# Half of a second adjacency load issued from ScalarE's queue instead of SyncE's, in a two-layer graph network

## The diff under test

The load of `adj_quad` is split by destination partitions. SyncE issues groups 0 and 1 where it issued all four before. ScalarE issues groups 2 and 3 one tile later, right behind its slope pass. Each half has semaphores of its own, and the transpose waits for both. The last load (step 63) is issued whole by SyncE.

```diff
-        quad_in = [sem(f"quad_in{r}") for r in range(QUAD)]
+        quad_lower_in = [sem(f"quad_lower_in{r}") for r in range(QUAD)]
+        quad_upper_in = [sem(f"quad_upper_in{r}") for r in range(QUAD)]
...
+        def load_quad(eng, m, groups, landed):
+            if m >= QUAD:
+                eng.wait_ge(adjt_ready, m - QUAD + 1)
+            j, c = m // T, m % T
+            first = c % HT * QN + c // HT * P
+            for q in groups:
+                eng.dma_start(adj_quad[q * S:(q + 1) * S, m % QUAD],
+                              adj[j, first:first + P, q * QN:(q + 1) * QN]
+                              .rearrange("(b r) k -> r b k", r=S)).then_inc(landed[m % QUAD], 16)
...
         @block.sync
...
-            def load_quad(m):
-                j, c = m // T, m % T
-                first = c % HT * QN + c // HT * P
-                for q in (0, 2, 1, 3):
-                    sp.dma_start(adj_quad[q * S:(q + 1) * S, m % QUAD],
-                                 adj[j, first:first + P, q * QN:(q + 1) * QN]
-                                 .rearrange("(b r) k -> r b k", r=S)).then_inc(quad_in[m % QUAD], 16)
...
-            load_quad(0)
+            load_quad(sp, 0, (0, 1), quad_lower_in)
...
                     if k in (2, 3):
-                        load_quad(k - 1)
+                        load_quad(sp, k - 1, (0, 1), quad_lower_in)
                     for m in turns[k] if k < B * T else ():
                         if m + QUAD < B * T:
-                            sp.wait_ge(adjt_ready, m + 1)
-                            load_quad(m + QUAD)
+                            load_quad(sp, m + QUAD, (0, 1), quad_lower_in)
+                            if m + QUAD == B * T - 1:
+                                load_quad(sp, m + QUAD, (2, 3), quad_upper_in)
...
         @block.scalar
...
+            def upper_quads(k):
+                if k in (1, 2, 3):
+                    load_quad(act, k - 1, (2, 3), quad_upper_in)
+                for m in turns[k - 1] if k > 0 else ():
+                    if m + QUAD < B * T - 1:
+                        load_quad(act, m + QUAD, (2, 3), quad_upper_in)
...
                 leaky(0, i)
+                upper_quads(i)
...
                     leaky(j, i)
+                    upper_quads(j * T + i)
...
             def transpose_adj(m):
-                dve.wait_ge(quad_in[m % QUAD], (m // QUAD + 1) * Q * 16)
+                dve.wait_ge(quad_lower_in[m % QUAD], (m // QUAD + 1) * 2 * 16)
+                dve.wait_ge(quad_upper_in[m % QUAD], (m // QUAD + 1) * 2 * 16)
```

## The computation

```
# x: 8 x 1024 x 128, adj: 8 x 1024 x 1024, all float32; B=8 batches
def L0(x, adj, W_a, bias):
    Xp = x @ W_a
    A = Xp @ Xp^T;  mag = norm(A, axis=2);  A = A / (mag * mag^T)
    e = where(A >= 0, A, -0.2 * A)
    att = softmax(where(adj > 0, e, -9e15), axis=2)
    return elu(att @ x + bias)
def L1(x, adj, weight, bias):
    return adj @ (x @ weight) + bias
x = layernorm(x + L0(x, adj));  out = layernorm(x + L1(x, adj))
```

## The kernel as it stood

| | |
|---|---|
| median of 3 | 454.54 us (453.62 to 454.72) |
| profiled execution | 456.91 us, span 455.1 us |
| PE (matmul) busy | 412.3 us, 91% |
| DVE busy | 382.1 us, 84% |
| ACT busy | 249.7 us, 55% |
| POOL busy | 104.1 us, 23% |
| chain that ended last | PE 57%, DVE 27%, ACT 6%, issue 6%, DMA 1% |
| SyncE's DMA queue (q1) | 87.92 MB, 80.0% of 16 engines' span |

### Its profile

The page is one execution under the profiler, slowest core; times in us unless marked ns, Lnnn a source line. Parts: engine busy times, 40 slices in busy tenths (PEclk is TensorE's granted clock), DMA queues, the critical chain, the costliest instruction groups (busy, mean ns, idle before and its releaser), DMA issues.

```text
span 455.1 us, 13560 instructions
## 1 busy us (share of the span) xinstructions
PE 412.3 (91%) x5585; PEld 324.7 (71%) x5585; DVE 382.1 (84%) x856; ACT 249.7 (55%) x410; POOL 104.1 (23%) x161
## 2 busy tenths in 40 slices
PE   8698898899989999799988999899999999979972
PEld 7587786867967697767966588776978577657631
DVE  1478899988899998998898988997899979988823
ACT  2285655664546664566547655476646645426242
POOL 0202011311014411260112510252112710132162
PEclk9798999999999999999999999999999999989987
DMA  6959269995897769996999969997698559951311
GB/s 191 233 190 248 90 170 243 248 252 158 222 245 210 213 177 263 239 239 177 239 233 220 204 178 263 254 231 180 198 249 219 187 152 223 244 128 48 95 46 46
DMA packets 90749, 89.24 MB, mean 196 GB/s; under 512 B 8256, under 2 KB 82496, under 8 KB 90688
## 3 DMA queue, kind: packets, MB, share of 16 engines
q1 hardware_dynamic: 89712, 87.92, 80.0%
q10 hardware_dynamic: 976, 0.46, 0.4%
HBM read 84.15 MB, written 4.19 MB: 194 GB/s over the span
## 4 chain that ended last, share of the span: by engine, by line
PE 57%; DVE 27%; ACT 6%; issue 6%; POOL 1%; DMA 1%; SPq 0%; DVEq 0%; POOLq 0%
PE h_ps L399 17%; PE bank_u L413 15%; DVE masked L784 6%; DVE p_t L794 6%; DVE adj_t L805 5%; PE s_ps L369 3%; PE s_ps L376 3%; PE s_ps L375 3%; ACT score L571 3%; PE s_ps L379 3%; PE bank_e L320 2%; DVE masked L778 2%; PE bank_e L350 2%; DVE h L846 2%; PE bank_e L413 2%
## 5 line engine op out<-in xcount | busy, mean ns | idle before, releaser
L575 ACT ACTIVATE masked<-masked,neg_max 128x1024 f32<-128x1024 f32 x64 | 73.6, 1150 | 80.5 <-DVE neg_max L784 80.5
L399 PE MATMUL h_ps<-x_rep,p_t 32*128 32x129 f32 x3072 | 100.6, 276 | 7.2 <-issue 7.2
L413 PE MATMUL bank_u<-adj_t,x 128*128 128x512 f32 x224 | 102.1, 603 | 3.7 <-ACT x L598 3.4
L784 DVE CUSTOM_DVE_ANT_0 masked<-score,masked 128x1024 f32<-128x1024 f32 x64 | 80.0, 1250 | 29.2 <-ACT score L571 28.6
L399 PEld LDWEIGHTS h_ps<-x_rep,p_t 32*128 32x128 f32 x3072 | 92.4, 188 | 16.9 <-issue 15.5
L571 ACT ACTIVATE score<-s_ps 128x1024 f32<-128x1024 f32 x64 | 65.4, 1022 | 56.9 <-PE s_ps L379 44.0
L805 DVE STREAM_TRANSPOSE adj_t<-adj_quad 128x1024 f32<-128x1024 f32 x64 | 78.1, 1228 | 1.9 <-DMA adj_quad<-in_adj_dram 1.7
L794 DVE STREAM_TRANSPOSE p_t<-masked 128x1024 f32<-128x1024 f32 x64 | 77.7, 1214 | 0.6
L413 PEld LDWEIGHTS bank_u<-adj_t,x 128*128 128x128 f32 x224 | 41.7, 194 | 49.2 <-issue 44.4
L712 POOL TENSOR_SCALAR var_eps<-mv 128x4 f32<-128x4 f32 x32 | 9.5, 297 | 210.3 <-DVE mv L835 210.0
L778 DVE TENSOR_SCALAR masked<-adj_nat 128x1024 f32<-128x1024 f32 x64 | 44.0, 688 | 7.1 <-DMA adj_nat<-in_adj_dram 2.4
(11 more groups left out here) (100 smaller groups left out, 516.6 us busy)
## 6 DMA issues: line engine op xcount, KB each, us to landing
adj_nat<-in_adj_dram SPq DMA_DIRECT2D x64, 512.0 KB, 6.7
adj_quad<-in_adj_dram SPq DMA_DIRECT2D x256, 128.0 KB, 4.2
x_rep<-in_x_dram SPq DMA_DIRECT2D x96, 128.0 KB, 4.8
x_nat<-in_x_dram SPq DMA_DIRECT2D x30, 128.0 KB, 5.0
out_dram<-z SPq DMA_DIRECT2D x56, 64.0 KB, 1.8
out_dram<-x1b SPq DMA_DIRECT2D x6, 64.0 KB, 1.7
x_nat<-in_x_dram ACTq DMA_DIRECT2D x2, 128.0 KB, 3.2
b_sb<-in_L_gnn_bias_dram SPq DMA_DIRECT2D x2, 64.0 KB, 5.7
```

The lines of the kernel that those rows point to most:

```text
L399: mm = pe.matmul(h_ps[:, a, 0:F + 1], p_t[group, half, (a + s) % Q * T + t, :], rows_x, start=(c == 0), stop=(c == C - 1))
L413: mm = pe.matmul(dst[:], x1[:, m, :], adj_t[:, (j * 2 + half) % RING, m, :], start=(m == 0), stop=(m == T - 1))
L575: nc.scalar.activation(masked[:, i % 2], masked[:, i % 2], ACT.Exp, scale=-1.0, bias=neg_max[:, j % 2, i:i + 1]).then_inc(exp_ready, 1)
L784: nc.vector.tensor_tensor_reduce(masked[:, i % 2], score[:, kept(i)], masked[:, i % 2], -1.0, TOP, ALU.add, ALU.min, neg_max[:, j % 2, i:i ...
```

## Expected

With bytes and arithmetic unchanged, the prediction weighed waits on the chain and ScalarE's slack: about 0.5 us gained from SyncE against +0.5 us at batch openings, about zero in sum, so 454.6 us, range 451.5 to 458.5.

## Measured

Change in run time: +1.1%.

| | before | changed |
|---|---|---|
| median, 20 executions each | 454.46 us | 459.35 us |
| ratio, 95% interval | | 1.0106 (1.0076 to 1.0137) |
| profiled execution | 456.91 us, span 455.1 us | 462.86 us, span 461.0 us |
| second profile | span 453.7 us | span 459.0 us |
| chain: PE, DVE, issue, ACT | 57%, 27%, 6%, 6% | 52%, 29%, 8%, 7% |

The change costs 4.9 us. The ratio is of the fast executions alone, those within 1.5% of the fastest of their kernel, while the medians are of all 20, one of 2312.98 us before included. The first profiled execution of each kernel lies above its median, by 2.5 and 3.5 us.

A forecast was written before the change was run, and what follows sets the result against it.

The forecast's parts named there:

- the sum is about zero: Whole kernel: about 0.5 us won by lighter SyncE issue against +0.5 us lost at batch openings.
- a lighter SyncE queue: VectorE's waits for adj_quad and adj_nat: at most 4.1 us returned over the span, about 0.5 us counted.
- loads as harmless once they land in time for their reader: Upper halves, asked for a tile later: still more than a tile against 4.2 us to landing.
- 0.86 us of issue per tile goes into ScalarE's stream: Behind ScalarE's slope pass: two moved issues per tile, about 0.86 us, against 1.6 us average idle there.
- The opening tile: Batch-opening tile, no ScalarE slack: four issues of 1.7 us, VectorE waits about 1.1 us, mostly regained; +0.5 us over eight batches.
- The counter-case: ScalarE's issues under full DMA load: up to 1.67 us each; one late microsecond per batch on PE's path gives 461 us.

## Looking back

### Why the prediction was wrong

The prediction was 454.6 us, with a range of 451.5 to 458.5 us and a chance of 0.39 for a time within 0.3% of the kernel before. Measured was 459.35 us against 454.46, a ratio of 1.0106 (1.0076 to 1.0137).

**Main cause.** In tiles 4 to 6 of a batch the moved loads make TensorE run out of instructions. Its program comes in 16 KB DMA packets of 256 instructions, over the 16 DMA engines that carry the data. All 53 pauses of over 0.5 us that waited for no engine and no data, in ten profiles, ended at the same place, 193 or 194 instructions past a multiple of 256. In the dense attention matmuls TensorE starts a block's worth in about 4 us (94 matmuls with their weight loads in 2.95 us), and a block that began 400 or more instructions past its boundary stopped it in 20 of 20 cases, for 2.5 us on average. TensorE's idle time of this kind was 7.5 and 7.6 us in the two profiles of the kernel before and 13.4 and 9.8 us in those of the changed one. Two complementary runs place the loss. With ScalarE issuing everywhere but in tiles 4 to 6 the kernel took 0.9997 (0.9953 to 1.0041) of the time before; with ScalarE issuing only in tiles 4 to 6 it took 1.0111 (1.0029 to 1.0193). With ScalarE's loads of those tiles shrunk to 512 bytes, at the same places, the idle time fell to 4.0 us and the ratio to 1.0042. With ScalarE issuing only small loads there, all data left on SyncE, the ratio was 1.0032 (0.9975 to 1.0088).

**The clock adds to it.** After a pause of 2.26 us the granted clock fell from the 2.4 GHz level to the 1.2 GHz level for 3.4 us, and 83 matmuls took 4.36 us instead of 2.72: 1.6 us more. Not every pause does that; after one of 2.07 us in the kernel before it stayed. In tiles 4 to 6 of batches 1 to 7 there was one such stretch in each profile of the kernel before and two in each of the changed one. The longer idle time there (4.2 and 2.2 us) and one more stretch (1.6 us) make an estimate of 5.8 and 3.8 us, against a loss of 5.1 and 3.3 us in these tiles. No run isolates the clock's part.

**The step that failed: "the sum is about zero".** The prediction set +0.5 us for held batch openings against -0.5 us for a lighter SyncE queue. Every term in it was a wait that a row named, for data, for an engine or for a queue. TensorE's own idle time that waits for nothing the profile shows, 7.5 us in the kernel before, stood in the same list of waits and was in no term; it rose to 13.4 and 9.8 us. The prediction also treated loads as harmless once they land in time for their reader. They did land in time: VectorE waited 2.0 us for adj_quad after and 1.7 before. What they delayed were the packets of TensorE's program on the same DMA engines, which no term had.

**The premise "0.86 us of issue per tile goes into ScalarE's stream".** For a plain tile that was too pessimistic. ScalarE's queue issues while its engine computes: in tile 7 of batch 3 two issues of 0.80 us in all started and ended within a slope pass of 1.03 us. Where four took 1.82 us, only what went beyond the pass held the engine.

**The opening tile.** It was priced at 1.7 us of issues, a wait of 1.1 us for VectorE, mostly got back, +0.5 us over all batches. Measured at the opening of batch 4: 1.82 us of issues, 0.90 us without work for ScalarE, and 0.30 us for VectorE. VectorE's idle time for h rose from 1.4 to 4.3 us in total. Outside tiles 4 to 6 the batches 1 to 7 became 1.3 and 1.0 us longer, and 1.6 and 3.1 us longer in the two other kernels whose openings are held the same way. If the openings are the reason, which no run isolates, the term was right in kind and too small by half or more. With small loads behind every slope pass, adjacency left on SyncE, the same tiles were no longer than before (210.1 us), so the reason stays open.

**The gain of 0.5 us from a lighter SyncE queue.** VectorE's 2.4 us wait for adj_nat did vanish. No run shows that it shortened the kernel, so the -0.5 us stay unshown.

**The counter-case, 461 us by issues of up to 1.67 us that hold ScalarE,** had almost the right time for mostly the wrong reason. Long issues do occur (1.78 us at most), but with all openings held and tiles 4 to 6 spared, the ratio was 0.9997.

**How instruction blocks travel.** The Trainium skill, "Runtime: NRT & Kernel Launch", section "Instruction fetch mechanics", describes blocks of 16 KiB, 256 instructions, that a sequencer fetches over a DMA queue of its own while it runs the one before. The 44 packets of 16 KB here agree, and so do the pauses at one place modulo 256. It calls the cost mostly hidden; here up to 13.4 us of TensorE idle time go with it. The Trainium skill, "DMA: Bandwidth & Descriptors", section "Queues, rings and completion order", says that each DMA engine takes turns between the queues it has work for, packet by packet. By that rule a second data queue would lengthen an instruction block's turn. No run here isolates it: with one data queue and the upper half issued late the idle time was 13.0 us too.

**What stays open.** Whether the second queue itself matters, or only when the loads come: the run with one data queue took 1.0376 of the time before, but in it the moved loads also held back others. And what the rest of about 0.4% is that stayed without the data (1.0042, 0.9996 to 1.0088). Its profile puts it outside tiles 4 to 6, but that is one execution; small loads in tiles 4 to 6 gave 1.0032 (0.9975 to 1.0088), which doesn't exclude a part of ScalarE held there.

### What to carry to other kernels

Before moving loads, look for idle time "by issue" on the engine with the densest instruction stream, and lay the packets of the instruction queue beside it: a program that arrives by DMA is a reader of the DMA engines that no semaphore and no row of transfers names. Pauses that recur at the same count of instructions modulo the block give it away. Keep bulk loads away from the stretch where that engine starts instructions fastest, or issue them before it; that a load lands in time for its own reader doesn't make it harmless. When a loss isn't where the moved instructions are, apply the change to one part of the loop at a time: two complementary halves placed this one.

### What the runs showed of the hardware

- TensorE stops at one place of its instruction blocks: all 53 pauses of over 0.5 us by issue between 24 and 430 us, in ten profiles, ended 193 or 194 instructions past a multiple of 256.
- TensorE's instruction blocks begin later when more data are asked for. Counted from instruction 165 past the boundary, near the earliest at which one began, a block began 2.1 us later on average with under 1.0 MB of loads and stores between issue and landing (169 blocks of all ten traces) and 4.8 us later with over 1.6 MB (70 blocks). The packet itself took 1.16 and 1.27 us.
- After a late block's packet ended, TensorE resumed 1.2 to 1.7 us later, in all 45 pauses of over 0.8 us at that place.
- ScalarE's queue issued two DMAs in 0.80 us while a slope pass of 1.03 us ran on the engine; four took 1.82 us and held it for 0.90 us.
- The granted clock's stretches at 1.2 GHz in tiles 4 to 6 lasted 3.4 us and cost 1.6 us where attention matmuls filled one (83 matmuls in 4.36 us instead of 2.72).
